# Graph network, one core: where the second round's residual comes from, and which engine adds it

## The edit

In the first round SyncE also loads x into `x_f`, VectorE adds the shift there (`shift_x`, one turn behind), and SyncE writes the result to a DRAM tensor `skip` three turns behind (`keep_x`). In the second round SyncE loads `skip` in place of x, one turn behind instead of two ahead. GpSimd no longer shifts; it adds `x_f` to the product with the gain and writes the table rows (`add_x`), which VectorE did. VectorE keeps the gain product, eight turns behind, and takes the statistics of the sum eleven turns behind. GpSimd's adds are put among the gathers by the rule "blocks before the last use minus 10", where the shifts had "minus 3". The table rows of the second round are stored 16 turns back instead of 14.

```diff
@@ fast_sync
-                lag = (9, 14)[layer]
+                lag = (9, 16)[layer]
...
                 def load_x(i):
                     k = i % X_RING
                     if i >= X_RING:
-                        sp.wait_ge(summed_f, i - X_RING + 1)
+                        if layer == 0:
+                            sp.wait_ge(kept[k], 16 * (i // X_RING))
+                        else:
+                            sp.wait_ge(summed_f, i - X_RING + 1)
                     parts = parts_at(i)
                     sp.dma_start(x_f[k][0:parts, :, :].rearrange("p s d -> p (s d)"),
-                                 rows(x, plan.at[i], parts)).then_inc(x_in_f[k], 16)
+                                 rows((x, skip)[layer], plan.at[i], parts)).then_inc(x_in_f[k], 16)
+
+                def keep_x(i):
+                    k = i % X_RING
+                    parts = parts_at(i)
+                    sp.wait_ge(x_shifted, i + 1)
+                    sp.dma_start(rows(skip, plan.at[i], parts),
+                                 x_f[k][0:parts, :, :].rearrange("p s d -> p (s d)")).then_inc(kept[k], 16)
+
+                if layer == 1:
+                    for k in range(X_RING):
+                        sp.wait_ge(kept[k], 16 * len(range(k, BLOCKS, X_RING)))
 
                 for i in range(-3, BLOCKS + lag):
                     if i + 3 < BLOCKS:
                         load_in(i + 3)
-                    if layer == 1 and 0 <= i + 2 < BLOCKS:
-                        load_x(i + 2)
+                    j = i + (2, -1)[layer]
+                    if 0 <= j < BLOCKS:
+                        load_x(j)
+                    if layer == 0 and 0 <= i - 3 < BLOCKS:
+                        keep_x(i - 3)
@@ fast_pool
-                def shift_x(i):
+                def add_x(i):
                     k = i % X_RING
-                    pool.wait_ge(x_in_f[k], 16 * (i // X_RING + 1))
-                    pool.tensor_tensor(x_f[k][:, :, :], x_f[k][:, :, :],
-                                       shift1_f[:, :].unsqueeze(1).to_broadcast([P, S, D]), ALU.add
-                                       ).then_inc(x_shifted, 1)
+                    pool.wait_ge(x_in_f[k], 16 * (len(range(k, BLOCKS, X_RING)) + i // X_RING + 1))
+                    if i % 4 == 0 and stored_before(2, i // 4):
+                        pool.wait_ge(stored[i // 4 % 3], stored_before(2, i // 4))
+                    pool.wait_ge(gained_f, i + 1)
+                    pool.tensor_tensor(row_slabs(i, D + 2)[:, :, 0:D], y_f[i % Y_RING][:, :, :], x_f[k][:, :, :], ALU.add
+                                       ).then_inc(summed_f, 1)
...
-                            while shifted_n < min(BLOCKS, plan.last_use[b_q] - 3):
+                            while added_n < min(BLOCKS, plan.last_use[b_q] - 10):
@@ fast_vector
+            def shift_x(i):
+                k = i % X_RING
+                dve.wait_ge(x_in_f[k], 16 * (i // X_RING + 1))
+                if i < X_RING:
+                    dve.wait_ge(applied, BLOCKS)
+                dve.tensor_tensor(x_f[k][:, :, :], x_f[k][:, :, :], shift1_f[:, :].unsqueeze(1).to_broadcast([P, S, D]),
+                                  ALU.add).then_inc(x_shifted, 1)
+                tick()
...
+                    if layer == 0 and 0 <= i - 1 < BLOCKS:
+                        shift_x(i - 1)
...
-                        dve.wait_ge(x_shifted, k + 1)
-                        if k % 4 == 0:
-                            batch_free(2, k // 4)
-                        dve.wait_ge(v_step, at)
-                        dve.tensor_tensor(to[:, :, 0:D], y[:, :, :], x_f[k % X_RING][:, :, :], ALU.add
-                                          ).then_inc(summed_f, 1)
-                        tick()
+                    k = i - 11
+                    if layer == 1 and 0 <= k < BLOCKS:
+                        to = row_slabs(k, D + 2)
                         dve.wait_ge(summed_f, k + 1)
                         at = moments(stat_b[k // 4 % 2], k, to[:, :, 0:D])
```

More of the change, by code:

```diff
@@ L353, in gnn_kernel @@
                                  "quad_split", "high_done"))
-            scales_done, spread_done, x_shifted = (
-                sem(n) for n in ("scales_done", "spread_done", "x_shifted"))
+            kept = sems("kept", X_RING)
+            scales_done, spread_done, x_shifted, gained_f = (
+                sem(n) for n in ("scales_done", "spread_done", "x_shifted", "gained_f"))
             pair_done, hot_ready_f, evicted, projected, tanh_done, normed_f = (
@@ L676, in fast_pool @@
                         if layer == 1 and b_layer == 1:
[L677 to L679 removed]
+                            while added_n < min(BLOCKS, plan.last_use[b_q] - 10):
+                                add_x(added_n)
+                                added_n += 1
                         pool.wait_ge(pair_done, b_layer * PAIRS + plan.last_pair[b_q] + 1)
@@ L686, in fast_pool @@
                 if layer == 1:
-                    for i in range(shifted_n, BLOCKS):
-                        shift_x(i)
+                    for i in range(added_n, BLOCKS):
+                        add_x(i)
         def spread(eng, i):
@@ L953, in small2 @@
                                          in1=rows_n[:, 0:c, D + 1], op0=ALU.mult, op1=ALU.mult).then_inc(cols_done, 1)
+            def shift_x(i):
[6 more added lines that the diff above has]
+                tick()
             for layer in range(2):
                 one_hots(layer, 0)
-                for i in range(BLOCKS + (3 if layer == 0 else 9)):
+                for i in range(BLOCKS + (3 if layer == 0 else 12)):
                     if i + 1 < BLOCKS:
@@ L969, in fast_vector @@
                     if layer == 1 and 0 <= k < BLOCKS:
[L970 removed]
                         dve.wait_ge(normed_f, k + 1)
[L972 to L974 removed]
+                        dve.tensor_tensor(y_f[k % Y_RING][:, :, :], y_f[k % Y_RING][:, :, :],
+                                          gain1_f[:, :].unsqueeze(1).to_broadcast([P, S, D]), ALU.mult
+                                          ).then_inc(gained_f, 1)
                         tick()
[L976 to L982 removed]
+                    k = i - 11
+                    if layer == 1 and 0 <= k < BLOCKS:
+                        to = row_slabs(k, D + 2)
                         dve.wait_ge(summed_f, k + 1)
```

2 lines of the change are left out of this document (1 added, 1 removed).

## The program it belongs to

```python
h = relu(layernorm(x))                       # block 1: two rounds of graph convolution
for W, b, g, be in ((W0, b0, g0, be0), (W1, b1, g1, be1)):
    h = segment_sum((h @ W)[src] * norm, dst) + b      # edges and the node itself
    h = tanh(h); h = layernorm(h) * g + be
x = x + h
h = relu(layernorm(x))                       # block 2
a = h + segment_sum(relu(h[src] + edge_attr), dst)
x = x + h + relu(relu(a @ mW1 + mb1) @ mW2 + mb2)
```

## Where the time went without the edit

| | us |
|---|---|
| runs shown, median (lowest to highest) | 2902.43 (2901.16 to 2912.98) |
| profiled execution, device time | 2900.96 |
| its span | 2899.1 |
| VectorE busy over the span | 2363.1 (82%) |
| TensorE busy | 2130.6 (73%) |
| ScalarE busy | 2021.1 (70%) |
| GpSimd busy | 1765.8 (61%) |

### Profiler output for the unedited kernel

One profiled execution on the slowest core, in us unless ns is written; L12 is line 12 of the kernel. 1 busy time (PEld: TensorE's weight loads), 2 busy tenths in 40 slices (PEclk: granted clock), 3 DMA queues, 4 the chain that ended last, 5 costly groups with the idle time before them and its releaser, 6 DMA issues.

```text
span 2899.1 us, 53761 instructions
## 1 busy us (share of the span) xinstructions
PE 2130.6 (73%) x15433; PEld 1913.3 (66%) x15433; DVE 2363.1 (82%) x8137; ACT 2021.1 (70%) x5708; POOL 1765.8 (61%) x2717
## 2 busy tenths in 40 slices
PE   0200039999999957677767778787179999999988
PEld 0100039998889957676667677786168888887877
DVE  4999847887777747999999999999968787777665
ACT  0039967998899666555666666546488999988756
POOL 4025667777777537887667756762077776765540
PEclk9999999999999779777888877768689999999869
DMA  0059945665556443444445444433256665655443
GB/s 14 1 218 381 371 156 144 178 176 169 162 173 178 114 163 108 128 129 142 149 146 146 138 136 152 142 109 124 106 149 176 183 178 173 168 167 156 141 115 102
DMA packets 234030, 446.67 MB, mean 154 GB/s; under 512 B 98093, under 2 KB 99128, under 8 KB 233732
## 3 DMA queue, kind: packets, MB, share of 16 engines
q1 hardware_dynamic: 189193, 374.34, 38.6%
q0 software_dynamic: 43680, 68.58, 11.2%
q10 hardware_dynamic: 859, 0.23, 0.0%
HBM read 286.58 MB, written 156.41 MB: 153 GB/s over the span
## 4 chain that ended last, share of the span: by engine, by line
PE 43%; DVE 35%; ACT 11%; POOL 5%; issue 3%; DMA 2%; SPq 1%; DVEq 0%; ACTq 0%
PE ps L1237 21%; DVE hot_ L918 9%; ACT rows_f_ L1053 6%; PE ps L1272 6%; PE ps L1282 6%; PE ps L1222 5%; PE ps L1253 5%; POOL got_f_ L682 5%; DVE stat_b_ L853 4%; DVE stat_a_ L853 4%; DVE rows_f_ L980 4%; DVE y_f_ L972 2%; DVE hot_p_ L747 2%; DVE low_f_ L892 2%; DVE square_f L833 1%
## 5 line engine op out<-in xcount | busy, mean ns | idle before, releaser
L682 POOL DMA_INDIRECT got_f_<-table,src_of x1365 | 1424.7, 1044 | 751.0 <-issue 370.5
L1237 PE MATMUL ps<-hot_,high_f_ 128*96 128x304 f32 (+46 forms) x3750 | 1044.3, 313 | 285.9 <-DVE hot_ L918 283.9
L1237 PE MATMUL ps<-hot_,low_f_ 128*96 128x304 f32 (+46 forms) x3750 | 1013.4, 308 | 0.0
L1237 PEld LDWEIGHTS ps<-hot_,high_f_ 128*96 128x96 f32 (+1 forms) x3750 | 704.1, 188 | 360.0 <-issue 195.4
L918 DVE TENSOR_SCALAR hot_<-node_at,dst_of 128x368 fp32r<-128x368 f32 (+33 forms) x1875 | 860.8, 498 | 46.7 <-PE ps L1237 42.3
L1237 PEld LDWEIGHTS ps<-hot_,low_f_ 128*96 128x96 f32 (+1 forms) x3750 | 706.5, 188 | 32.0
L1066 ACT COPY z_f_<-ps 97x1024 f32<-97x1024 f32 (+2 forms) x294 | 301.1, 1024 | 365.5 <-PE ps L1237 364.6
L1078 ACT ACTIVATE y_f_<-ps,ds 128x96 f32<-128x96 f32 x1568 | 388.6, 377 | 104.5 <-PE ps L1253 104.4
L1222 PE MATMUL ps<-ident_f,in_f_ 128*97 128x128 f32 (+1 forms) x1568 | 226.3, 292 | 265.3 <-DMA in_f_<-table 265.3
L853 DVE BATCH_NORM_STATS2 stat_a_<-y_f_ 128x6 f32<-128x96 f32 x1952 | 385.7, 245 | 5.9 <-ACT y_f_ L1078 5.8
L1222 PEld LDWEIGHTS ps<-ident_f,in_f_ 128*97 128x97 f32 (+1 forms) x1568 | 198.5, 181 | 265.6 <-DMA in_f_<-table 265.6
(11 more groups left out here) (117 smaller groups left out, 2807.7 us busy)
## 6 DMA issues: line engine op xcount, KB each, us to landing
x_f_<-in_x SPq DMA_DIRECT2D x146, 384.0 KB, 3.9
table<-rows_f_ SPq DMA_DIRECT2D x98, 396.0 KB
in_f_<-table SPq DMA_DIRECT2D x98, 396.0 KB
table<-rows_f_ SPq DMA_DIRECT2D x98, 392.0 KB
in_f_<-table SPq DMA_DIRECT2D x98, 392.0 KB
table<-rows_f_ SPq DMA_DIRECT2D x98, 388.0 KB
in_f_<-table SPq DMA_DIRECT2D x98, 388.0 KB
out<-y_f_ SPq DMA_DIRECT2D x97, 384.0 KB, 4.5
```

Source lines behind the costliest of these rows:

```text
L682: pool.indirect_dma_start(out=got_f[g][:, u * w:(u + 1) * w], out_offset=None, in_=table[:, :], in_offset=bass.IndirectOffsetOnAxis(ap=src ...
L1237: last = pe.matmul(acc[0:w, h, :].rearrange("m (s p) -> m s p", p=P)[:, :, p0:p0 + pw], part[:, u * wide_w:u * wide_w + w], hot_view(slot, ...
```

## Forecast, written ahead of the run

GpSimd was taken to bound the first round, VectorE the second. Second round -118 + 25 + 4 = -89 us, first 12 + 24 = +36: 2900.96 - 89 + 36 = 2848, with the median 1.5 above it 2850 us; range 2812 to 2897.

## Measured

The edit saved 0.68% of the run time.

The changed kernel takes 2884.79 us (median of 5 runs, 2877.91 to 2888.31) where the kernel before takes 2902.43. The ratio is 0.9932 with a 95% interval of 0.9912 to 0.9952: 17.6 us faster, and the forecast was 52 us. The time lies in the stated range, but the gain is a third of the forecast one.

The account below looks back on a forecast made before the run.

Parts of the forecast that it names:

- (a): Second round: VectorE loses 98 adds, -103 us for the work and -15 for waits, together -118 us.
- (b): Second round: GpSimd gets an add for each shift at the same price, 1.84 us each.
- (c): Second round: GpSimd's arithmetic lengthens VectorE's one-hots by 63 us as before; no change counted, possibly a gain up to about 20.
- (d): Second round: GpSimd's adds come late behind queued gathers, 25 us, between 0 and 60.
- the queue rival: Second round: GpSimd's in-order queue becomes the clock, VectorE waits over 60 us for sums; 2896 us, chance 0.16.
- (e): First round: VectorE gets 98 shifts, 93 us, mostly hidden in its waits; TensorE waits more, +12 us, bounds 0 and 40.
- (f): First round: VectorE's shifts lengthen GpSimd's gathers, +24 us, between 15 and 34.
- (g): First round: 77 MB more of DMA transfers, a busy share of 0.80, hidden under the gathers' issue; 0 us counted.
- second round freed less: Adds behind gathers stall VectorE, 60 to 75 us, and the first round grows 36 to 45; 2896 us, chance 0.16.
- More than the sum: VectorE's first-round shifts hide wholly and the second round's late adds find slack; 2807 us, chance 0.13.
- DMA: First round: x and skip transfers push back the landing of gathers, round grows by 36 + 105; 2954 us, chance 0.07.
- no effect: Second round: the sum was never on VectorE's path, so nothing is gained there; 2938 us, chance 0.02.

Follow-up runs that it names:

- a ring of 11: The changed kernel with 11 buffers for ScalarE's tanh rows in place of 10, and three edge-attribute buffers in place of five; 2878.62 us.

## Looking back

### Why the prediction was wrong

**What bounds the rounds: right.** The first round was GpSimd's. Its first to last gather went from 594 to 633 us, and 455 x 0.086 = 39 us of longer gathers account for it. The second was VectorE's.

**(a) VectorE loses the add: right.** Its busy time fell by 113 us, where 103 were forecast. An estimate from the runs parts them: between the first gathers of the rounds, the run with the add on VectorE is busy for 828.65 us, 94 of them the adds; the changed kernel, without adds, for 870.42, so GpSimd's arithmetic holds VectorE for 136 us there, where it was 155 before. The fall is the add's own 94 us and 19 us less hold.

**(b) The price of GpSimd's add: right,** 1.81 us against 1.84.

**(c) The hold of GpSimd's arithmetic on VectorE: right as far as it went.** The new adds hold VectorE about as the shifts did: the one-hots take 313 us in the second round, 47 more than in the first, where it was 63, and the 19 us less lie within the 20 that the prediction allowed. What the prediction didn't draw from it is the larger lesson. It had the 63 us in its rows and the stretch of 1.93 us, priced the hold as unchanged, and never asked what it costs in all: 166 us.

**(d) The late adds: the step that failed.** The term was put at 25 us with bounds of 0 and 60. VectorE waits 78.9 us for sums, above the 60 us that the prediction named as the sign of the queue rival, and the round fell short by 89 - 50 = 39 us. Two things were wrong in the working, and one right. It counted an add as late only by the gathers of its own piece, and left out the start of the round. That begins as the first round runs, with GpSimd never pausing; when the first product was ready, its add was still 49 us away, and the stalls of 30.3 and 9.1 us for blocks 0 and 1 are half of VectorE's waits. And it counted pieces of twelve gathers as 18.3 us against 18.3, a slack of nothing, and called that fitting: four of the seven waits in the steady part, 3.9 to 8.9 us and 22.1 together, stand behind pieces of twelve. The other three stand behind the pieces of 14, 17 and 20 and are 5.4, 9.2 and 2.7 us, 17.3 together, where the prediction had 21. So the part that it priced was right, and 61.5 of the 78.9 us are what it put at next to nothing. The run with minus 9 takes all seven away, and 30 us with them; that with minus 8 leaves one of 4.0 us and 26 at the start, and gains 53 us; minus 12 shows how steep it is behind the edge. "ScalarE's tanh needs the sum no earlier than the statistics" was wrong as well (174.0 us of waits), but without weight: with a ring of 11 these fall by 103 us, the round by 4.

**(e) VectorE's load in the first round: at most some 5 us, where 12 were given.** TensorE's waits for VectorE grew by more than forecast, from 64.7 to 118.0 us, but the longer gathers account for the whole growth of the round, so these waits were not on its path.

**(f) The longer gathers: 28 to 35 us, where 24 were taken** between bounds of 15 and 34. The upper bound, a chance of a start in the instruction times its mean rest, was the better guess. The round's growth, 38 against a forecast 36 (29 to 39 over all executions), was met by two errors of opposite sign: that it came out so near is luck. The rows decided rightly against the rule of the Trainium skill by which (f) would be zero (SBUF — State Buffer, "Who interferes with whom": a tensor_tensor doesn't hold up descriptor generation, which the page calls inferred): gathers inside such an instruction take 1.345 to 1.565 us in place of 0.943. The same section's sentence that VectorE with two SBUF inputs contends with a GpSimd instruction that reads SBUF fits these numbers, if a gather's reading of its indices (the tile `src_of`) counts as such a read; no run shows that it is this read that waits.

**(g) The DMAs: right,** at a share of 0.79 (forecast 0.80) and no cost by the run without the shift.

**The rivals.** What happened is the one called "second round freed less": adds behind gathers stall VectorE, for a price of 68 us. It was given 0.16 and a time of 2896, for 60 to 75 us in (d) and 36 to 45 in the first round. For the measured 50 us the sum would have needed 64 us in (d) (-118 + 64 + 4), just above its bound of 60. "More than the sum", "DMA" and "no effect" are out.

**What stays open.** With minus 9 VectorE waits as little for sums as with minus 8 (33.3 and 30.0 us), and yet its second round is 19 us longer (964 and 945); its busy time is larger by the same 19 us (882 and 863 us). That more of its work meets GpSimd's adds is likely, but no run parts it. Nor does a run take away the stall at the start alone.

### What to carry to other kernels

Before you hand arithmetic from a full engine to one that looks free, look for stretches of the full engine's instructions beside the free one's: here GpSimd's 1.84 us cost VectorE 1.6 us each, and both kernels that did all of it on VectorE (2767 and 2813 us) beat the best shared one that was tried (2832). In an in-order list the place of a moved instruction is a term of the sum: compare the time at which its input is ready with the time at which its engine gets to it, at the start of a round too, where the engine may still be behind. A piece of work that "just fits" has no slack and is to be priced as late some of the time. And among waits the one of the engine that has no spare time counts, not the largest.

### What was not expected of the hardware

A gather that starts inside a 0.95 us instruction of VectorE with both inputs in SBUF took 1.345 us on the average in the changed kernel's third round and 1.565 us inside the first round's shifts; one that starts inside an instruction as long with one input in PSUM took 0.943 us. The DMA engines took 77 MB more at a busy share of 0.84 without lengthening a round whose gathers use them (651 us). And four blocks' difference in the place of an add in GpSimd's list was worth 424 us (2832 to 3256).
